# A mixture layer in 64 rounds of two 64-slot half visits in place of 79 visits of 128 slots

## The chip, the core and the metric

The kernel runs on one core of one Trainium2 chip. The metric is device time in microseconds (us) of one execution. The core has a matrix engine (TensorE, PE in the profile, with PEld for its weight loads), a vector engine (DVE), a scalar engine (ACT), GpSimd (POOL), a sequencer that here only issues transfers (SP), and 16 DMA engines that all queues share.

## The reference, cut to what matters

Two layers of attention and mixture feed-forward run over 8 x 128 tokens of width 256. The change lies in the mixture of the second layer: 32 experts of hidden width 176, 6 chosen for each token, all in float32.

```
E, H, M, TOPK = 32, 256, 176, 6          # xf: 1024 tokens x 256
combine = zeros((T, E)).at[arange(T)[:, None], topk_idx].add(topk_w)
g = einsum('th,ehm->etm', xf, gate_w)
u = einsum('th,ehm->etm', xf, up_w)
eo = einsum('etm,emh->eth', silu(g) * u, down_w)
routed = einsum('te,eth->th', combine, eo)
```

Only the chosen pairs need computing: 1024 x 6 = 6144 pairs of a token and an expert.

## The kernel before, in words

The pairs are sorted by expert into 6144 slots, which make 48 tiles of 128. An expert's slots can begin and end inside a tile, so a *visit* is one tile with one expert: 48 + 31 = 79 visits at most. In a visit all 128 slots of the tile go through the expert's weights, and a weight of zero takes the foreign slots out.

Every engine has its own program in order, written out by hand, and semaphores tie them together. For each tile POOL gathers 128 token rows from DRAM (`gather`, L525), PE turns them over (`tile_T`, L1660) and ACT copies them to a store that holds all tiles (L774). For each visit DVE copies the visit's tile out of that store (`visit_x`, L1109); PE multiplies by gate and up weights at once (`visit_gate_up`, L1670, 352 columns, two halves of the width); ACT and DVE form the hidden rows; PE turns them over (`visit_hidden_T`, L1679) and multiplies by the down weights (`visit_down`, L1689, 256 columns); ACT scales by the weight (L787), and POOL scatters the 128 rows to `pair_rows` in DRAM (`scatter`, L530). A float32 product is two PE instructions for each one in the program, so a visit has 4 of L1670 and 4 of L1689.

The expert's number is only known at run time. PE reads it with a `value_load` and indexes the gate and up weights, which lie in SBUF for all 32 experts (four quarters, loaded at L427). The down weights of a visit come from DRAM into one of three buffers (`visit_weights` on SP, L440 the `value_load`, L441 the transfer), after the visit three earlier has left the buffer:

```
def visit_weights(j):
    k = j % NW                                  # NW = 3
    if j >= NW:
        sp.wait_ge(y2_done, j - NW + 1)         # a visit_down has ended
    e = sp.value_load(visit_expert_id[...])
    sp.dma_start(wd[k][0:MC], ...)              # 176 KB
```

PE's loop runs `visit_gate_up(j + 1)`, `tile_T(j + 3)` while tiles are left, `visit_hidden_T(j)`, `visit_down(j - 1)`.

At the end SP loads the six rows of each token back (8 loads of 768 KB), DVE adds up the six (L1341) and adds the sum to the residual rows (L1344), and ACT sends each of the 8 blocks out. Ahead of the visits two tables of slots are made by small matmuls (L1646), one for tiles and one for visits. Some matmuls exist only to keep PE running (`keep_clock`, L1361, and L1396, L1397, L1401, L1558); L1396 and L1397 use 64 columns of the array each.

Of the kernel before, what the change touches and what calls it, by code (L numbers as in the profile page):

```python
# [27 lines left out]
P = 128  # L28
B, S, D = 8, 128, 256
T = B * S  # L30
# [30 lines left out]
NTILE = T * K1 // SLOTS  # L61
NV = NTILE + E1 - 1
# [6 lines left out]
NXG, NW, NY = 7, 3, 8  # L69
AHEAD = 3  # L70
SPAN = NV + E1 - 1
CODE = 32 * SLOTS
# [4 lines left out]
QUARTERS = E1 // QE  # L77
QTILES = QW // P
# [5 lines left out]
def build(nc, a, out):  # L84
    with ExitStack() as ctx:
# [21 lines left out]
        mem = sb("mem", [P, KBD_WORDS + ARENA])  # L107
        KBD = mem[:, 0:KBD_WORDS].rearrange("p (b t h s) -> p b t h s", b=B, t=KT, h=TH)
        arena = mem[:, KBD_WORDS:KBD_WORDS + ARENA]
        wq = mem[:, 0:QUARTERS * 2 * KT * QW].rearrange("p (q n m) -> p q n m", q=QUARTERS, n=2 * KT)  # L110
        wq_units = mem[:, 0:QUARTERS * 2 * KT * QW].rearrange("p (u m) -> p u m", m=M1)
        tri = sb("tri", [P, P], BF16)
        ones_bf = sb("ones_bf", [P, P], BF16)
        ones_row = sb("ones_row", [P, E1])
        token_id = sb("token_id", [P, B])
        own = sb("own", [P, 1])
        unit_steps = sb("unit_steps", [P, E1])
# [4 lines left out]
        dense_at = nc.sbuf_base  # L122
# [7 lines left out]
        assert nc.sbuf_base - dense_at >= 4 * NTILE * D  # L130
        x_all = nc.alloc_sbuf_tensor_at("x_all", [P, NTILE, KT, SLOTS], F32, offset=dense_at)
# [64 lines left out]
        quarter = 2 * KT * QW  # L196
        place = [quarter]
        hotU = [carve(mem, place, SLOTS, PG, dt=BF16) for _ in range(GROUPS_B)]
        rank_steps = carve(mem, place, SLOTS, PG, dt=BF16)
        hotW, tokW, hotV, tokV = [], [], [], []  # L200
        for _ in range(GROUPS_B):
            same = [place[0]]
            hotW.append(carve(mem, place, NTILE, PG, dt=BF16))
            tokW.append(carve(mem, same, NTILE, PG, dt=F16))
        tile_steps = carve(mem, place, NTILE, PG, dt=BF16)
        assert place[0] <= 2 * quarter, place
        place = [2 * quarter]
        for _ in range(GROUPS_B):
            same = [place[0]]
            hotV.append(carve(mem, place, NV, PG, dt=BF16))  # L210
            tokV.append(carve(mem, same, NV, PG, dt=F16))
        visit_steps = carve(mem, place, NV, PG, dt=BF16)
        after_slot = carve(mem, place, NTILE, E1 + 1, dt=BF16)
        pick_rows = carve(mem, place, K1, NV)
        picked_row = carve(mem, place, K1, NV)
        spare_rows = carve(mem, place, NV + 1)
        assert place[0] <= KBD_WORDS, place
        place = [0]
        pair_in = carve(mem, place, B, K1, D)
        pair_sum = carve(mem, place, B, D)  # L220
        assert place[0] <= QUARTERS * quarter

        place = [KBD_WORDS + router_words - KT * T]
        assert place[0] >= QUARTERS * quarter
        wd = [carve(mem, place, KT, D) for _ in range(NW)]
        xs = [carve(mem, place, KT, SLOTS) for _ in range(2)]
        assert place[0] <= KBD_WORDS + router_words
        place = [KBD_WORDS + router_words]
        ys = [carve(mem, place, D) for _ in range(NY)]
        assert place[0] <= KBD_WORDS + router_words + 8 * B * EXPERTS[1]  # L230
        place = [KBD_WORDS + router_top]
        slot_hot = carve(mem, place, SPAN, E1, dt=BF16)
        assert place[0] <= KBD_WORDS + ARENA
        place = [0]
        xg = [carve(xh[:, :, :].rearrange("p b d -> p (b d)"), place, ROW) for _ in range(NXG)]
        assert place[0] <= B * D
# [5 lines left out]
        pair_code, pair_tile, pair_rank, pair_expert = (carve(V_words, place, PAIRS, dt=U32) for _ in range(4))  # L242
        tile_bf, rank_bf, expert_bf, visit_bf = (carve(V_words, place, PAIRS, dt=BF16) for _ in range(4))
        gather_ids = carve(V_words, place, NTILE, dt=U32)
        scatter_ids = carve(V_words, place, NV, dt=U32)
        spare_ids, visit_row = (carve(V_words, place, NV) for _ in range(2))
        slot_token = carve(V_words, place, NTILE)
# [3 lines left out]
        slots_to, slots_before, code_from, last_visit, ended = (  # L251
            sb(name, [P, E1]) for name in ("slots_to", "slots_before", "code_from", "last_visit", "ended"))
        code_steps, expert_steps = (sb(name, [P, E1]) for name in ("code_steps", "expert_steps"))
        end_slot = sb("end_slot", [P, E1], U32)
        visit_expert, visit_unit = (sb(name, [P, 1]) for name in ("visit_expert", "visit_unit"))
        visit_expert_id, visit_unit_id, visit_tile_id = (
            sb(name, [P, 1], U32) for name in ("visit_expert_id", "visit_unit_id", "visit_tile_id"))
        slot_pos, top_codes = sb("slot_pos", [P, NTILE]), sb("top_codes", [P, B, 8])
        slot_weight = sb("slot_weight", [P, SPAN])
        weight = [sb(f"weight{k}", [P, 1]) for k in range(2)]  # L260
        weighed_slot = [sb(f"weighed_slot{k}", [P, E1]) for k in range(2)]
        weighed_visit = [sb(f"weighed_visit{k}", [P, E1]) for k in range(2)]
        weighed = sb("weighed", [P, E1])
# [37 lines left out]
        counts_ready, codes_ready, hotU_ready, hotW_ready, tokW_ready, slots_ready = (  # L301
            sem(n) for n in ("counts_ready", "codes_ready", "hotU_ready", "hotW_ready", "tokW_ready", "slots_ready"))
        xs_ready = sem("xs_ready")
        hotV_ready, tokV_ready, visits_ready, visits_read = (
            sem(n) for n in ("hotV_ready", "tokV_ready", "visits_ready", "visits_read"))
# [3 lines left out]
        xg_in = [sem(f"xg_in{k}") for k in range(NXG)]  # L309
        wt_in = [sem(f"wt_in{k}") for k in range(NW)]  # L310
        xs_T, xs_out, gu2_done, silu2_done, h2_done, hT2_ready, hT2_out, y2_done, ys_ready, weight_ready, slot_weighed = (
            sem(n) for n in ("xs_T", "xs_out", "gu2_done", "silu2_done", "h2_done", "hT2_ready", "hT2_out",
                             "y2_done", "ys_ready", "weight_ready", "slot_weighed"))
        placed = [sem(f"placed{k}") for k in range(NY)]
        quarter_in = [sem(f"quarter_in{k}") for k in range(QUARTERS)]
# [5 lines left out]
        pair_rows = nc.dram_tensor("pair_rows", (K1 * T + NY * SLOTS, D), F32, kind="Internal").ap()  # L321
# [15 lines left out]
        def visits_placed(k, n):  # L337

            return 16 * len(range(k, n, NY))

        def out_bank(b):

            return bank[6 if isinstance(b, int) and b == B - 1 else 7]

# [14 lines left out]
        def _(sp):  # L359
# [66 lines left out]
            def load_part(k, t):  # L426
                sp.dma_start(wq[:, k, :, t * P:(t + 1) * P],  # L427
                             a["w1"][SHARED[1] + k * QTILES + t, :, 0:GU].rearrange("p (n m) -> p n m", n=2 * KT)).then_inc(quarter_in[k], 16)

            def load_quarter(k):  # L430
                for t in range(QTILES):
                    load_part(k, t)
# [1332 lines left out]
```

## Time and profile before

| what | value |
|---|---|
| time, median of 3 runs (lowest to highest) | 577.83 us (574.97 to 579.77) |
| profiled execution, own time / span of the trace | 574.12 us / 572.4 us |
| PE, DVE, ACT, POOL busy | 504.3, 362.8, 215.2, 194.1 us |
| mean granted TensorE clock (1 is full) | 0.948 |
| visits, from the first L1670 to the end of the last L1689 | 330.7 to 536.7 us |
| from there to the end of the span | 35.7 us |

The span is the time from the first to the last instruction in the trace; a share of it by engine says how busy an engine was, not whether the end waited for it. A stage is therefore read by itself, below by windows of the span and by instructions in order of time.

### The profile page before, as it was taken

What the parts mean: (1) busy time and instruction counts of PE and PEld (TensorE: products, weight loads), DVE (VectorE), ACT (ScalarE), POOL (GpSimd) and SP (SyncE); (2) the same over time, 40 slices, a digit from 0 to 9 for tenths busy, and PEclk for the clock granted to TensorE, in tenths of its full rate; (3) what the DMA queues carried; (4) which work ended last, traced back from release to release, by engine and by line L of the source; (5) the groups of instructions that cost most, each with busy time, mean ns of one, the idle gap of its engine ahead of it and who ended that gap; (6) DMA issues with size and microseconds to landing.
All of it is one profiled execution on the core that took longest, in us unless ns stands there. A gap on an engine that the chain in (4) does not pass through costs nothing.

```text
span 572.4 us, 9486 instructions
## 1 busy us (share of the span) xinstructions
PE 504.3 (88%) x2376; PEld 360.4 (63%) x2384; DVE 362.8 (63%) x1063; ACT 215.2 (38%) x433; POOL 194.1 (34%) x191
## 2 busy tenths in 40 slices
PE   6999789999999699999889997899999999999400
PEld 2444468788887367778777765577767666677300
DVE  6699865456666977788699754344545444444298
ACT  0930045443443445566535333334434433333200
POOL 2577502000000000013331547577777744444300
PEclk9999989999999999999999599899999999999855
DMA  7322200233311000002170499965555534334491
GB/s 248 103 53 79 81 1 28 86 111 128 102 63 57 0 2 1 0 0 66 42 198 10 134 296 299 285 194 180 182 166 179 172 127 136 133 129 136 144 410 52
DMA packets 58611, 68.86 MB, mean 120 GB/s; under 512 B 6509, under 2 KB 50141, under 8 KB 58437
## 3 DMA queue, kind: packets, MB, share of 16 engines
q1 hardware_dynamic: 49253, 46.83, 26.7%
q0 software_dynamic: 6096, 17.44, 9.3%
q10 hardware_dynamic: 3216, 4.06, 2.2%
q8 instruction: 19, 0.31, 0.2%
q14 instruction: 27, 0.22, 0.1%
HBM read 55.67 MB, written 12.64 MB: 119 GB/s over the span
## 4 chain that ended last, share of the span: by engine, by line
PE 62%; DVE 19%; issue 8%; DMA 5%; POOL 2%; ACT 2%; DVEq 1%; POOLq 0%; SPq 0%
PE psum L1421 14%; PE psum L1670 12%; PE psum L1689 9%; PE psum L1441 5%; DVE mem L1341 4%; PE psum L1581 4%; DMA xh<-token_rows,V_words 4%; PE psum L1591 3%; DVE mem L876 3%; PE psum L1679 2%; PE psum L1646 2%; PE psum L1604 2%; PE psum L1361 2%; DVE mem L1234 1%; POOL pair_rows L530 1%
## 5 line engine op out<-in xcount | busy, mean ns | idle before, releaser
L1670 PE MATMUL psum<-mem 128*128 x316 | 109.5, 469 | 1.8 <-issue 0.8
L530 POOL DMA_INDIRECT pair_rows<-mem,V_words x79 | 79.8, 1010 | 73.6 <-ACT mem L787 55.3
L1689 PE MATMUL psum<-mem,V_words 88*128 88x256 f32 x316 | 82.2, 382 | 4.6 <-issue 2.8
L511 POOL TENSOR_TENSOR w_lo<-w_raw,w_hi 128x512 fp32r<-128x512 f32 (+1 forms) x13 | 13.9, 1092 | 185.7 <-ACT w_hi L626 158.0
L1670 PEld LDWEIGHTS psum<-mem 128*128 128x128 f32 x316 | 57.0, 190 | 30.1 <-issue 10.0
L787 ACT ACTIVATE mem<-psum,weight 128x256 f32<-128x256 f32 x79 | 37.5, 474 | 64.7 <-PE psum L1689 64.7
L1109 DVE COPY mem<-x_all 128x256 f32 x79 | 24.9, 315 | 58.1 <-PE psum L1670 46.1
L1689 PEld LDWEIGHTS psum<-mem,V_words 88*128 88x128 f32 x316 | 53.8, 190 | 11.1 <-issue 4.4
L525 POOL DMA_INDIRECT xh<-token_rows,V_words x48 | 50.6, 1054 | 28.0 <-DVE V_words L1035 13.0
L1421 PE MATMUL psum<-xT_hi,w_hi 128*128 128x512 f32 x120 | 49.1, 409 | 4.4 <-DVE mem L1136 2.9
L780 ACT ACTIVATE V_words<-psum 128x176 f32<-128x176 f32 x79 | 25.1, 317 | 63.4 <-PE psum L1670 63.4
L1421 PE MATMUL psum<-xT_lo,w_hi 128*128 128x512 f32 x120 | 47.3, 394 | 0.0
L1421 PE MATMUL psum<-xT_hi,w_lo 128*128 128x512 f32 x120 | 47.2, 393 | 0.0
L1101 DVE CUSTOM_DVE_ANT_0 weighed_visit<-slot_weight,mem 128x32 f32<-128x32 f32 x79 | 16.9, 213 | 35.4 <-issue 21.2
L494 POOL TENSOR_TENSOR mem<-mem 128x1024 f32 (+2 forms) x17 | 30.5, 1799 | 23.5 <-PE psum L1379 13.6
L645 ACT ACTIVATE mem<-psum 128x512 f32<-128x512 f32 x30 | 17.9, 598 | 54.2 <-PE psum L1421 54.2
L1581 PE MATMUL psum<-mem 128*128 128x512 f32 (+1 forms) x64 | 32.6, 591 | 0.5
L1591 PEld LDWEIGHTS psum<-V_words,mem 128*128 128x128 f32 x256 | 31.2, 192 | 2.9 <-issue 1.6
L1121 DVE COPY V_words<-psum 88x256 f32<-88x256 f32 x79 | 32.7, 414 | 0.2 <-PE psum L1679 0.2
L1591 PE MATMUL psum<-V_words,mem 128*128 128x17 f32 (+1 forms) x256 | 31.4, 255 | 1.3 <-ACT mem L736 1.1
L1679 PE MATMUL psum<-ident,V_words 128*88 128x128 f32 x158 | 30.4, 274 | 0.0
L731 ACT ACTIVATE mem<-mem 128x512 f32<-128x512 f32 x32 | 20.2, 630 | 27.2 <-DVE mem L1234 27.2
(222 smaller groups left out, 936.7 us busy)
## 6 DMA issues: line engine op xcount, KB each, us to landing
mem<-in_w_dram SPq DMA_DIRECT2D x79, 176.0 KB
mem<-in_w_dram SPq DMA_DIRECT2D x44, 256.0 KB, 5.9
mem<-pair_rows SPq DMA_DIRECT2D x8, 768.0 KB, 9.2
w_raw<-in_w_dram SPq DMA_DIRECT2D x13, 384.0 KB, 3.0
mem<-comb_rows SPq DMA_DIRECT2D x8, 512.0 KB, 3.6
mem<-lag_rows_dram SPq DMA_DIRECT2D x16, 128.0 KB, 2.9
pair_rows<-mem,V_words POOLq DMA_INDIRECT x79
V_words<-in_ctx_v_dram ACTq DMA_DIRECT2D x1, 1088.0 KB, 6.2
```

The source lines that it names most:

```text
L494: return pool.tensor_tensor(kv[k][:, t0 * B:t1 * B], src.unsqueeze(3).broadcast_to([P, n, A_HD, A_HD]), src.unsqueeze(2).broadcast_to([P, ...
L525: pool.indirect_dma_start(xg[k], None, token_rows, bass.IndirectOffsetOnAxis(ap=gather_ids[:, NTILE - 1 - j:NTILE - j], axis=0), bounds_ch ...
L530: pool.indirect_dma_start(pair_rows, bass.IndirectOffsetOnAxis(ap=scatter_ids[:, j:j + 1], axis=0), ys[j % NY], None, bounds_check=K1 * T ...
L787: act.activation(ys[j % NY], bank[Y_BANK[j % 2]][:, 0:D], ACT.Copy, scale=weight[j % 2][:, 0:1]).then_inc(ys_ready, 1)
L1121: dve.tensor_copy(hTs[j % 2][0:MC], bank[HT_BANK[j % 2]][0:MC, 0:KT * SLOTS].rearrange("p (c s) -> p c s", c=KT)).then_inc(hT2_out, 1)
L1421: mm = pe.matmul(bank[2 * h + g], wp[:, w], xp[:, c, x], start=m == 0, stop=m == 3 * KT - 1)
L1441: mm = pe.matmul(bank[4 + 2 * c + h], wp[:, w], hp[:, x], start=first and m == 0, stop=last and m == 2, skip_group_check=True)
L1581: pe.matmul(bank[j], qc[k][:, t, :], KBD[:, bass.ds(b, 1), t, h:h + HQ, :].rearrange("p o h s -> p (o h s)"), start=False, stop=True).then ...
L1591: mm = pe.matmul(out_bank(b)[:, c:c + C_HD + 1], PTs[j % 2][:, h, :], V[:, bass.ds(b, 1), head, :].rearrange("p o c -> p (o c)"), start=Tr ...
L1670: mm = pe.matmul(bank[GU_BANK[j % 2]][:, 0:2 * M1].rearrange("p (n m) -> p n m", n=2), xs[j % 2][:, c, :], wq_units[:, bass.ds(u + c * QE, ...
L1679: mm = pe.transpose(bank[HT_BANK[j % 2]][0:MC, c * SLOTS:(c + 1) * SLOTS], hs[j % 2][:, c * MC:(c + 1) * MC], ident[:])
L1689: mm = pe.matmul(bank[Y_BANK[j % 2]][:, 0:D], hTs[j % 2][0:MC, c, :], wd[k][0:MC, c, :], start=c == 0, stop=c == KT - 1)
```

## The change

The slots are sorted as before but cut into 96 pieces of 64. A *half visit* is one piece with one expert, 96 + 31 = 127 at most, and a *round* is two half visits: 64 rounds. A round has its own gather of 128 rows, so there is no store of tiles: ACT copies the turned rows straight to `xs`. One slot table with 64 columns replaces the two. In a round the first 64 slots use one expert's weights and the last 64 those of another, or the same. PE does each half with 64 columns of the array: the first half's weights are indexed in SBUF, gate and up in `w_gu` as before and down in `w_down`, which now holds all 32 experts. The second half's gate and up weights are copied by a transfer from `w_gu` to `w_second` (SBUF to SBUF, 128 partitions x 4 runs of 176 numbers, 352 KB), its down weights come from DRAM to `d_second` (176 KB); both have two buffers, filled by `second_weights` on SP. The gate and up weights are loaded in 16 parts of 704 KB and the down weights in 4 of 1408 KB, and five of these stand on SP between the second and the third call of `second_weights`. At the end PE adds three of the six rows of each token and DVE the other three. The filler matmuls are other ones, and the first product on POOL waits for all 8 normalised blocks.

```diff
 E1, K1, M1 = EXPERTS[1], TOPK[1], HID[1]
 SLOTS = P
-NTILE = T * K1 // SLOTS
-NV = NTILE + E1 - 1
+PARTS = 2
+SUB = SLOTS // PARTS
+NR = -(-(T * K1 // SUB + E1 - 1) // PARTS)
...
-NXG, NW, NY = 7, 3, 8
-AHEAD = 3
+NXG, NXS, NY, NW = 7, 2, 5, 2
+SPARE = 8
+AHEAD = 2
...
+            def load_gate_up(n, k):
+                src = a["w1"][SHARED[1] + k * QTILES:SHARED[1] + (k + 1) * QTILES, :, n * P:(n + 1) * P]
+                dst = w_gu[:, n, k * QW:(k + 1) * QW].rearrange("p (t m) -> p t m", m=P)
+                sp.dma_start(dst, src.rearrange("t p m -> p t m")).then_inc(gate_up_in[k], 16)
...
-            def visit_weights(j):
+            def second_weights(j):
                 k = j % NW
+                e = sp.value_load(visit_expert_id[j:j + 1, 1:2], min_val=0, max_val=E1 - 1)
+                sp.wait_ge(gate_up_in[last_expert(j) // QE], 16 * NB)
+                if j == 0:
+                    sp.wait_ge(scatter_ready, 1)
+                if j >= NW:
+                    sp.wait_ge(gu2_done, j - NW + 1)
+                sp.dma_start(w_second[k], w_units[:, bass.ds(e, NB, E1), :]).then_inc(second_in[k], 16)
                 if j >= NW:
                     sp.wait_ge(y2_done, j - NW + 1)
-                e = sp.value_load(visit_expert_id[j:j + 1, 0:1], min_val=0, max_val=E1 - 1)
-                sp.dma_start(wd[k][0:MC], down_rows[bass.ds(e * M1 + SHARED[1] * P, M1), :].rearrange("(c p) d -> p c d", c=KT)).then_inc(wt_in[k], 16)
...
+                sp.dma_start(d_second[k][0:MC], down_rows[bass.ds(e * M1 + SHARED[1] * P, M1), :].rearrange("(c p) d -> p c d", c=KT)).then_inc(wt_in[k], 16)
...
             for j in range(NW):
-                visit_weights(j)
...
+                second_weights(j)
+            for k in range(1, QUARTERS):
+                load_gate_up(3, k)
+                if k > 1:
+                    load_down(k)
+            for j in range(NW, NR):
+                second_weights(j)
...
-            for j in range(NV):
-                if j + NXG < NTILE:
+            for j in range(NR):
+                if j + NXG < NR:
                     gather(j + NXG)
...
             for b in range(B):
                 dve.wait_ge(pairs_loaded[b], 16)
-                dve.tensor_reduce(pair_sum[:, b], pair_in[:, b].rearrange("p k d -> p d k"), AX.X, ALU.add).then_inc(pairs_added, 1)
-                dve.wait_ge(x_new, 12)
+                for k in range(K1 // 2, K1):
+                    dve.wait_ge(x_new, 12 + (K1 // 2) * b + k - K1 // 2)
+                    dve.tensor_tensor(X[:, b], X[:, b], pair_in[:, b, k], ALU.add).then_inc(x_new, 1)
+                dve.wait_ge(x_new, 12 + (K1 // 2) * (b + 1))
                 dve.wait_ge(pairs_added, b + 1)
-                dve.tensor_tensor(X[:, b], X[:, b], pair_sum[:, b], ALU.add).then_inc(out_ready, 1)
+                dve.tensor_tensor(X[:, b], X[:, b], bank[b][:, 0:D], ALU.add).then_inc(out_ready, 1)
...
             def visit_gate_up(j):
-                u = pe.value_load(visit_unit_id[j:j + 1, 0:1], min_val=0, max_val=2 * KT * E1 - 3 * QE - 1)
-                pe.wait_ge(xs_ready, j + 1)
-                pe.wait_ge(quarter_in[min(j, E1 - 1) // QE], 16 * QTILES)
+                e = pe.value_load(visit_expert_id[j:j + 1, 0:1], min_val=0, max_val=E1 - 1)
+                pe.wait_ge(xs_out, j + 1)
+                pe.wait_ge(gate_up_in[last_expert(j) // QE], 16 * NB)
                 if j >= 2:
                     pe.wait_ge(h2_done, j - 1)
+                pe.wait_ge(second_in[j % NW], 16 * (j // NW + 1))
                 for c in range(KT):
-                    mm = pe.matmul(bank[GU_BANK[j % 2]][:, 0:2 * M1].rearrange("p (n m) -> p n m", n=2),
-                                   xs[j % 2][:, c, :], wq_units[:, bass.ds(u + c * QE, 2, KT * QE), :], start=c == 0, stop=c == KT - 1)
+                    for g, w in enumerate((w_units[:, bass.ds(e + c * E1, 2, KT * E1), :], w_second[j % 2][:, c:NB:KT, :])):
+                        part = slice(g * SUB, (g + 1) * SUB)
+                        mm = pe.matmul(bank[GU_BANK[j % 2]][part, 0:2 * M1].rearrange("p (n m) -> p n m", n=2),
+                                       xs[j % NXS][:, c, part], w, start=c == 0, stop=c == KT - 1)
                 mm.then_inc(gu2_done, 1)
...
+            for j in range(NR + 1):
+                if j + 1 < NR:
+                    e[j + 1] = visit_gate_up(j + 1)
+                if j + AHEAD < NR:
                     tile_T(j + AHEAD)
-                if j < NV:
+                if j < NR:
                     visit_hidden_T(j)
                 if j > 0:
-                    visit_down(j - 1)
+                    visit_down(j - 1, e.pop(j - 1))
+            keep_clock(30, 0, cmask[:].rearrange("p h s -> p (h s)"), ident_bf)
+            pe.wait_ge(ys_ready, NR)
+            for b in range(B):
+                pe.wait_ge(pairs_loaded[b], 16)
+                for k in range(K1 // 2):
+                    mm = pe.matmul(bank[b][:, 0:D], ident[:], pair_in[:, b, k], start=k == 0, stop=k == K1 // 2 - 1)
+                mm.then_inc(pairs_added, 1)
```

On SP, in the middle of the visits before: L427 loads parts of the gate and up weights, L440 waits for a `visit_down` and reads an expert's number, L441 transfers that expert's down weights.

```order
L427 DMA mem<-in_w_dram 128x4x128 x2
L440 TENSOR_LOAD visit_expert_id [waits y2_done]
L440 ISA x2
L441 ISA
L441 DMA mem<-in_w_dram 88x2x256
```

On SP, in the middle of the rounds now: L461 is the copy to `w_second`, L464 the load of `d_second`, L455 the read of the next round's expert.

```order
L461 ISA [waits gu2_done,gate_up_in1]
L461 DMA mem<-mem 128x4x176
L464 ISA [waits y2_done]
L464 DMA mem<-in_w_dram 88x2x256
L455 TENSOR_LOAD visit_expert_id
L455 ISA x2
L461 ISA [waits gu2_done,gate_up_in1]
L461 DMA mem<-mem 128x4x176
```

The new copy of each round stands behind the wait for `visit_down` of the call before it.

On PE, in the middle of the visits before, from a `visit_down` (L1689) through the next `visit_gate_up` (L1670):

```order
L1689 MATMUL psum<-mem,V_words 128x256 [waits ys_ready,wt_in0,hT2_out]
L1689 MATMUL psum<-mem,V_words 128x256
L1664 TENSOR_LOAD visit_unit_id
L1664 ISA x2
L1670 ISA [waits h2_done,quarter_in1,xs_ready]
L1670 MATMUL psum<-mem 128x352
L1670 ISA
L1670 MATMUL psum<-mem 128x352
```

On PE, at the same place now, where L1666 is `visit_down` and L1643 the next `visit_gate_up`:

```order
L1666 ISA [waits ys_ready,wt_in0,down_in0,hT2_out]
L1666 MATMUL psum<-w_down,V_words 64x256
L1666 MATMUL psum<-mem,V_words 64x256
L1666 ISA
L1666 MATMUL psum<-w_down,V_words 64x256
L1666 MATMUL psum<-mem,V_words 64x256
L1634 TENSOR_LOAD visit_expert_id
L1634 ISA x2
L1643 ISA [waits h2_done,second_in1,gate_up_in1,xs_out]
L1643 MATMUL psum<-mem 64x352 x2
L1643 ISA
L1643 MATMUL psum<-mem 64x352 x2
```

Each matmul of a visit has become two of 64 columns, and a `visit_gate_up` also waits for `second_in`, the landing of its round's copy.

On SP, ahead of the third call of `second_weights`, now (L434 and L440 are loads of gate and up and of down weights):

```order
L464 DMA down_spare<-in_w_dram 88x2x256
L434 DMA mem<-in_w_dram 128x11x128 x2
L440 DMA w_down<-in_w_dram 88x16x256
L434 DMA mem<-in_w_dram 128x11x128
L440 DMA w_down<-in_w_dram 88x16x256
L455 TENSOR_LOAD visit_expert_id
```

Five loads have moved to this place, between the calls for the rounds 1 and 2.

## Rows read from the trace of the kernel before

**Rows 1.** The page, part 1: busy time, share of the span and instructions of each engine.

```profile
PE 504.3 (88%) x2376; PEld 360.4 (63%) x2384; DVE 362.8 (63%) x1063; ACT 215.2 (38%) x433; POOL 194.1 (34%) x191
```

**Rows 2.** Windows by stage: length, busy us of five engines (instructions), PEclk, DMA share, GB/s.

```profile
334.00:358.00 24.00, 21.01 (x95) 14.66 (x96) 10.58 (x60) 8.25 (x23) 14.59 (x14) 1.00 1.08 293
358.00:455.00 97.00, 93.14 (x426) 67.10 (x425) 44.56 (x243) 38.25 (x106) 70.37 (x68) 0.98 0.64 195
536.00:572.40 36.40, 0.69 (x4) 0.26 (x2) 24.67 (x16) 0.47 (x1) 2.47 (x3) 0.55 0.54 212
```

**Rows 3.** Timeline of PE, one visit: start, length, instructions.

```profile
427.62 1.35 PE L1670 MATMUL psum<-mem 128*128 x4
428.81 0.38 PE L1660 MATMUL psum<-ident,xh 128*128 128x128 f32 x2
...
429.25 1.03 PE L1689 MATMUL psum<-mem,V_words 88*128 88x256 f32 x4
430.11 0.46 PE L1670 MATMUL psum<-mem 128*128 x1
```

**Rows 4.** Timeline of PE where two fillers use 64 columns each.

```profile
57.64 1.02 PE L1379 MATMUL psum<-mem 128*128 128x512 f32 x2
58.59 0.51 PE L1396 MATMUL psum<-mem,ident 128*64 128x352 f32 x1
...
58.94 0.46 PE L1396 MATMUL psum<-mem,ident 128*64 128x352 f32 x1
58.95 0.46 PE L1397 MATMUL psum<-mem,ident 128*64 128x352 f32 x1
59.23 0.46 PE L1396 MATMUL psum<-mem,ident 128*64 128x352 f32 x1
```

**Rows 5.** Timeline of POOL, gathers and scatters in turn.

```profile
423.29 1.03 POOL L530 DMA_INDIRECT pair_rows<-mem,V_words  x1 [0.31 <-issue]
...
425.97 1.03 POOL L530 DMA_INDIRECT pair_rows<-mem,V_words  x1 [0.31 <-ACT mem L787]
```

**Rows 6.** Timeline of all engines: a visit_down and the SP transfer behind it.

```profile
335.78 1.03 PE L1689 MATMUL psum<-mem,V_words 88*128 88x256 f32 x4
...
337.74 0.37 SPq L441 DMA_DIRECT2D mem<-in_w_dram  x1
```

**Rows 7.** Line L441 by itself: duration ns min/median/max of issuing one transfer.

```profile
L441 SPq DMA_DIRECT2D mem<-in_w_dram x79: 332/332/705, 319.6 to 532.9; - x79
```

**Rows 8.** DMA issues: count, KB each, median us from issue to landing.

```profile
w_raw<-in_w_dram SPq DMA_DIRECT2D x13, 384.0 KB, 3.0
...
out_dram<-X ACTq DMA_DIRECT2D x8, 128.0 KB, 1.8
...
xh<-token_rows,V_words POOLq DMA_INDIRECT x48, 4.1
```

**Rows 9.** Timeline of PE, its last matmuls.

```profile
535.58 1.10 PE L1689 MATMUL psum<-mem,V_words 88*128 88x256 f32 x4 [0.21 <-DVE V_words L1121]
```

**Rows 10.** Windows of 1 and 3 us, columns as in rows 2.

```profile
540.00:541.00 1.00, 0.00 (x0) 0.00 (x0) 0.00 (x0) 0.00 (x0) 0.00 (x0) 0.50 0.02 4
...
359.00:362.00 3.00, 2.81 (x9) 1.53 (x8) 1.20 (x6) 0.74 (x3) 1.83 (x2) 0.50 1.05 276
362.00:363.00 1.00, 1.00 (x4) 0.85 (x5) 0.18 (x3) 0.00 (x0) 0.24 (x1) 0.84 1.00 279
```

**Rows 11.** Timeline of PE in that stretch.

```profile
360.55 0.63 PE L1660 MATMUL psum<-ident,xh 128*128 128x128 f32 x2
360.98 0.63 PE L1679 MATMUL psum<-ident,V_words 128*88 128x128 f32 x2
```

**Rows 12.** Timeline of PE: the first two visits.

```profile
330.67 2.63 PE L1670 MATMUL psum<-mem 128*128 x8 [0.77 <-issue]
```

**Rows 13.** Timeline of DVE: the sums at the end, first and last of 8.

```profile
544.73 2.74 DVE L1341 TENSOR_REDUCE mem<-mem 128x256 f32<-128x1536 f32 x1 [9.29 <-DMA mem<-pair_rows]
...
569.81 0.42 DVE L1344 TENSOR_TENSOR X<-X,mem 128x256 f32<-128x256 f32 x1
```

More of the change, by code:

```diff
@@ L207, in build @@
[L207 to L217, printed above, removed]
+            hotV.append(carve(rows_xh, place, NR, PG, dt=BF16))
@@ new lines, in build @@
+            tokV.append(carve(rows_xh, same, NR, PG, dt=F16))
+        assert place[0] <= B * D
+        place = [0]
+        xg = [carve(rows_xh, place, ROW) for _ in range(NXG)]
+        assert place[0] <= B * D
+        place = [rows_at]
+        place_steps = carve(mem, place, SLOTS, PG, dt=BF16)
+        round_steps = carve(mem, place, NR, PG, dt=BF16)
+        pick_rows = carve(mem, place, K1, NR)
+        picked_row = carve(mem, place, K1, NR)
+        spare_rows = carve(mem, place, NR)
@@ new lines, in build @@
+        assert place[0] <= rows_at + KT * T
+        place = [rows_at]
+        slot_hot = carve(mem, place, NR, E1, dt=BF16)
+        place[0] = max(place[0], rows_at + (SLOTS + NR) * PG // 2)
+        w_second = [carve(mem, place, NB, M1)]
+        assert place[0] <= rows_at + KT * T
+        place = [KBD_WORDS + 6 * T]
+        xs = [carve(mem, place, KT, SLOTS) for _ in range(NXS)]
+        d_second = [carve(mem, place, KT, D)]
+        assert place[0] <= KBD_WORDS + 7 * T
+        d_second.append(down_spare)
@@ L218, in build @@
+        place = [KBD_WORDS + router_words]
+        ys = [carve(mem, place, D) for _ in range(NY)]
+        w_second.append(carve(mem, place, NB, M1))
+        assert place[0] <= KBD_WORDS + router_words + 8 * B * EXPERTS[1]
+        assert down_from >= place[0] and router_top <= ARENA
         place = [0]
         pair_in = carve(mem, place, B, K1, D)
-        pair_sum = carve(mem, place, B, D)
-        assert place[0] <= QUARTERS * quarter
-        place = [KBD_WORDS + router_words - KT * T]
@@ L234, in build @@
[L234 to L236 removed]
+        assert place[0] <= NB * E1 * M1
         place = [0]
@@ L1393, in _ @@
             spare = kv[0][:, 0:B].rearrange("p b j i -> p (b j i)")
[L1394 to L1401 removed]
+            keep_clock(4, 3, spare)
             pe.wait_ge(conv_out, A_HEADS)
@@ L1553, in experts @@
                 to_rows(1)
-            for _ in range(3):
-                for g in range(4):
-                    cols = slice(32 * g, 32 * g + 32)
-                    pe.matmul(bank[7][cols, 0:2 * M1], ident[:, cols], (spare, other)[g % 2][:, 0:2 * M1], start=True, stop=True)
+            keep_clock(5, 7, spare)
             transpose_norm(1, 0, XBANK[0][0])
```

409 lines of the change are left out of this document (174 added, 235 removed).

## The prediction, made before the run

> **What bounds the kernel now.** I read the page first: PE is busy 88% of the span, far ahead of the others [rows 1]. Then windows by stage, because a share is a mean over stages. From 358 to 455 us PE works 93.1 of 97 us while POOL works 70; in the last 36.4 us PE does next to nothing and DVE adds up [rows 2]. So the visits are bound by PE, and the end by what it loads and adds. The stretch 334 to 358 is the exception: 293 GB/s with a DMA share of 1.08, PE busy 21 of 24 us, because the later quarters of the weights are still arriving [rows 2].
>
> Then one visit on PE in order of time. It starts at 427.62 and the next at 430.11, a pitch of 2.49 us with no idle time: 1.19 for gate and up, 0.44 for the two kinds of turning, 0.86 for down [rows 3]. POOL's pitch for a gather and a scatter is 425.97 - 423.29 = 2.68 us [rows 5]. Read by these two alone, 64 rounds at 2.68 take 172 us against 48 visits at 2.49 and 31 without a gather, and the change would win.
>
> **What decides instead is the order of waits on SP**, and it is worked through here because everything else is small beside it. PE's order in the rounds is: gate and up of j, turning, down of j-2, gate and up of j+1. SP's order is: copy for j, wait for down of j-2, down weights of j, read the expert of j+1, copy for j+1. So the copy for j+1 is issued only after down of j-2 has ended, and the very next thing on PE is gate and up of j+1, which waits for that copy. Behind this wait on PE stand the turnings and the down of the round: nothing is left that PE could do meanwhile. Two buffers would allow the copy earlier (its own condition, that gate and up of j-1 has left the buffer, was met a whole round before), but it queues behind the wait that belongs to the down weights. Each round is therefore a sum with no overlap: PE's work plus the way from the end of a down to the landing of the copy.
>
> **The way (L).** First SP. Before, a down started at 335.78 and ended 1.03 later, at 336.81, and SP's transfer behind it began at 337.74 [rows 6]: 0.93 us for waking, reading the expert and setting registers. In the changed order the load of the down weights comes ahead of that reading: 0.33 to issue it [rows 7] and 0.10 for its registers (an estimate), 1.36 in all. Second the landing. No row shows a transfer from SBUF to SBUF. The nearest in size is 384 KB into SBUF at 3.0 us; the bounds are 1.8 (128 KB out of SBUF) and 4.1 (gathers, which share their engines with scatters) [rows 8]. I take 3.2, a little over the first, since the copy goes in runs of 704 bytes beside a scatter and a gather. Third, 0.15 for PE to wake (an estimate). L = 1.36 + 3.2 + 0.15 = 4.7 us, from 3.3 to 5.6.
>
> The Trainium skill (DMA: Bandwidth & Descriptors, Anatomy of one DMA) puts a transfer at about 2.0 us plus its bytes at 436 GB/s, most of it the wait for the receipt of the write, which is heaviest for HBM. By it the copy would land in an estimated 2.8 us and the sum below would be 25 us less; no run yet shows that price for a copy inside SBUF.
>
> **PE's work in a round.** Does a round's pair of 64-column matmuls cost one matmul or two? The fillers L1396 and L1397 have exactly this shape: they start 10 ns apart and the next pair follows 0.29 us later [rows 4], as much as a single 352-column matmul takes of a visit (1.19 / 4 = 0.30) [rows 3]. So I take one; two would add 2.05 us to a round. Going from 128 to 64 columns shows at L1379 to L1396: 58.59 instead of 57.64 + 2 x 0.43 = 58.50, so 0.09 us [rows 4], twice a round, 0.2. With the drain of the last down, a record that outlasts its pitch by 0.17, the work is 2.49 + 0.2 + 0.17 = 2.86 us at full clock.
>
> The Trainium skill (TensorEngine Tiling (Array Packing), Tiling Modes) says that a change of tiling mode drains the engine, without a price. If that were a whole drain of 0.17 instead of 0.09, the sum would be 10 us more. The row here is on the side of the smaller.
>
> But the clock will not stay full. After its last matmul (535.58 + 1.10 = 536.68) [rows 9] PE was idle, and from 540 on the granted clock is 0.50 [rows 10], the 1.2 GHz level: it fell within 3.3 us. In a round PE would sit idle for 4.7. From 359 to 362 the clock is at the low level too, after waits of the visits, and comes back in the 363rd microsecond, some 3.2 us later, with PE working nearly all the time [rows 10]. At that level a pair of turnings takes 0.43 [rows 11] where it took 0.22. So a round begins at half clock: 2 x 2.49 + 0.37 = 5.3 us if it stays there, and if the clock returns after 3.2 us or somewhat later, about 4.6. I take 4.9. The round is 4.9 + 4.7 = 9.6 us; its bounds are 4.3 + 3.3 = 7.6 and 5.3 + 5.6 = 10.9.
>
> **Start and end.** The first gate and up was at 330.67 [rows 12]. One table less shortens DVE's way there, but the first copy waits for the scatter's indices, so I leave it at 331. Between the copies for rounds 1 and 2 stand three loads of 704 KB and two of 1408 KB, 5.05 MB, which at 293 GB/s [rows 2] take 17 us; the copy for round 2 stands behind them in SP's queue. I put gate and up of round 2 at 350 (345 to 355). 62 rounds follow.
>
> At the end 35.7 us lay between the last down and the end of the span. DVE's sums ran from 544.73 to 570.23, 25.5 us [rows 13]; four adds of 0.42 a block and their waits are 2.0, 16 us for eight. The loads then have to keep up: a block of 768 KB takes 2.7 us at 293 GB/s, which would make it 21. PE's three additions cost 1.28 a block at full clock (0.43 each, half of L1689's 0.86) and 2.56 at half, again 20.5. I take 8 us off (4 to 9.5): 28. The changed fillers, a POOL with less to prepare and a later first product touch engines that are far from their bound [rows 1] or PE while it waits; I cost them at nothing, at most 3 us either way if that cover is gone.
>
> **The sum.** 350 + 62 x 9.6 + 28 = 973 us of span; the profiled execution took 1.7 more than its span (574.1 against 572.4), so 975. The median of the runs was 3.7 above the profiled execution; against that scale nothing changes. Low 350 + 62 x 7.6 + 28 + 2 = 851, high 1056.
>
> **The rivals.**
>
> *The copy is hidden* (the other side). If the copy for j+1 were under way before down of j-2 ended, as its own buffer allows, a round would be POOL's 2.68 and the whole 350 + 62 x 2.68 + 28 + 2 = 546 us, 5% faster. For it speaks that PE and POOL have the time. Against it speaks the order of SP's rows, in which nothing passes a wait. It decides from L below 0.3 us (round 3.1: 350 + 192 + 30 = 572), and every landing in the trace is over 1.8. Chance 4%.
>
> *The clock stays full.* PE then needs 2.86 and the round is 7.6: 851 us. For it: from 334 to 358 PE was idle 3 of 24 us and the clock stayed full [rows 2]. Against it: the idle time here is 4.7 of 7.6 us in every round, and 3.3 sufficed at the end. Chance 12%.
>
> *The copy lands late*, as its 512 runs collide with scatter, gather and down weights: 5.5 us where I take 3.2, round 11.9, 1118 us. Against it: all transfers of a round are some 800 KB, which at 293 GB/s take under 3 us of 9. Chance 8%.
>
> *My forecast*: low clock at the start of each round and a landing near 3.2, chance 76%.
>
> **How the numbers follow.** I predict 975. The range 848 to 1058 takes in the bounds of the round and the rival with a full clock; the two outer rivals stay outside. A measurement of this kernel tells about 1% from no change. Only the hidden copy ends faster, 0.04; within 1% is the narrow strip between it and the rest, 0.01; slower 0.95.
>
> **What would show it.** In the changed trace PE waits for `mem<-mem` ahead of L1643 some 60 times, 4 to 5 us each, and SP's line of the down weights waits for PE; PE's busy share falls under 65% and its clock shows many low slices from 350 us on; the two matmuls of a pair start within 20 ns. The landing of `mem<-mem` is 2.8 to 3.6. The end after the last down is under 31 us. I am wrong if rounds follow each other in under 5 us, if pairs take turns on PE (round near 12), or if the copy lands within 1.5 us.

## The result: 1.80 times the time of before

The changed kernel takes 1037.83 us (median of 4 runs, 1036.46 to 1039.42), the kernel before 577.0 (574.97 to 579.77): a ratio of 1.7985 with a 95% interval of 1.7935 to 1.8036. Forecast were 975 us and a range of 848 to 1058.

The page of the changed kernel: part 1, the TensorE clock of part 2, the shares of part 4's chain by engine, and two groups of part 5 with the idle time ahead of them.

```profile
PE 647.0 (62%) x2782; PEld 363.8 (35%) x2782; DVE 306.8 (30%) x838; ACT 208.4 (20%) x411; POOL 192.7 (19%) x188
...
PEclk9999999999896656666666666666666666666669
...
PE 51%; DMA 23%; SPq 11%; DVE 8%; issue 6%; ACT 1%; DVEq 0%; POOL 0%; POOLq 0%
...
L1643 PE MATMUL psum<-mem 128*64 (+1 forms) x512 | 166.2, 803 | 356.8 <-DMA mem<-mem 356.8
...
L550 POOL DMA_INDIRECT pair_rows<-mem,V_words x64 | 65.6, 1024 | 541.4 <-ACT mem L801 541.1
```

PE's share fell from 88% [rows 1] to 62%; it is not busier, the span is longer, and its own busy time grew as well, from 504 to 647 us. Ahead of the gate and up products PE waits 356.8 us for `mem<-mem`, the copy inside SBUF. POOL waits 541 us, but for ACT, which waits for PE; that long idle time is only a consequence.

The waits of two engines: what waited, for what, us in total, times, longest.

```profile
PE psum L1643 <- DMA mem<-mem: 356.8, 63, 29.0
SPq L464 <- PE psum L1666: 505.0, 62, 16.3
```

Read together, the two rows are the loop: SP stands 505 us at the load of the down weights until `visit_down` is done, PE stands 357 us until the copy, which SP issues behind that load, has landed. One round, all engines but PEld, at half way:

```profile
600.86 2.61 PE L1643 MATMUL psum<-mem 128*64 x8 [4.93 <-DMA mem<-mem]
603.41 0.69 PE L1630 MATMUL psum<-ident,xh 128*128 128x128 f32 x2
...
605.77 0.38 PE L1666 MATMUL psum<-w_down,V_words 88*64 x1
605.77 0.38 PE L1666 MATMUL psum<-mem,V_words 88*64 88x256 f32 x1
...
606.36 0.37 SPq L464 DMA_DIRECT2D mem<-in_w_dram  x1
607.52 1.03 POOL L550 DMA_INDIRECT pair_rows<-mem,V_words  x1 [7.84 <-ACT mem L801]
607.73 0.66 SPq L461 DMA_DIRECT2D mem<-mem  x1
...
612.02 1.44 PE L1643 MATMUL psum<-mem 128*64 x4 [5.87 <-DMA mem<-mem]
```

Down ends at 606.15; then nothing runs on PE until 612.02. Over the rounds between 400 and 1000 us (57 that the timeline shows whole) the mean is 10.23 us: 4.75 from the first gate and up product to the start of the last down product, 0.60 to the issue of the down load, 1.36 to the issue of the copy, 3.52 to the next gate and up product. The last down product takes 0.38 of the 0.60, so PE's work is 5.13 and the way without any work 5.10. SP's copies by themselves (ns min/median/max, then us from issue to landing):

```profile
L461 SPq DMA_DIRECT2D mem<-mem x64: 656/662/5575, 325.3 to 996.9; - x64
...
DMA to landing us min/median/max: 2.9/3.2/17.6
```

The maxima belong to the start. There SP's issue of the first copy took 5 us, while loads issued ahead of it had not yet landed, and the copy of round 2 stood behind five more:

```profile
325.33 5.16 SPq L461 DMA_DIRECT2D mem<-mem  x1
...
337.83 6.22 SPq L434 DMA_DIRECT2D mem<-in_w_dram  x2
344.09 3.14 SPq L440 DMA_DIRECT2D w_down<-in_w_dram  x1
347.28 4.34 SPq L434 DMA_DIRECT2D mem<-in_w_dram  x1
351.66 6.97 SPq L440 DMA_DIRECT2D w_down<-in_w_dram  x1
359.66 5.58 SPq L461 DMA_DIRECT2D mem<-mem  x1
```

PE's rows to these: rounds 0 and 1, and round 2 after a wait of 29 us.

```profile
343.22 4.10 PE L1643 MATMUL psum<-mem 128*64 x16 [16.28 <-DMA mem<-mem]
...
376.87 2.62 PE L1643 MATMUL psum<-mem 128*64 x8 [28.96 <-DMA mem<-mem]
```

By windows (columns as in [rows 2]), the start, a stretch of the rounds, and the end:

```profile
334.00:358.00 24.00, 4.68 (x20) 1.85 (x20) 1.22 (x7) 1.01 (x3) 0.00 (x0) 0.64 0.93 200
500.00:700.00 200.00, 102.38 (x398) 43.15 (x394) 17.40 (x80) 23.24 (x60) 39.62 (x39) 0.67 0.26 78
1010.00:1037.70 27.70, 20.20 (x80) 11.49 (x78) 13.30 (x32) 0.47 (x1) 0.98 (x1) 0.97 0.69 270
```

In the rounds PE works half the time, on a clock whose mean is 0.67, and the DMA engines are idle for three quarters: no resource is full. The last down ends at 1010.4 and the span at 1037.7, 27.3 us where 35.7 had been.

### The profile page after: what moved, and what is told of

The parts are those of the page before. It is cut to its first block, busy times and chain, and to the rows that moved or that the text cites. A ratio compares the mean times of both kernels' runs of the same rounds, so it can differ in the third digit from the quotient of the medians.

```text
span 1037.7 us, 9829 instructions
## 1 busy us (share of the span) xinstructions
PE 647.0 (62%) x2782; PEld 363.8 (35%) x2782; DVE 306.8 (30%) x838; ACT 208.4 (20%) x411; POOL 192.7 (19%) x188
## 4 chain that ended last, share of the span: by engine, by line
PE 51%; DMA 23%; SPq 11%; DVE 8%; issue 6%; ACT 1%; DVEq 0%; POOL 0%; POOLq 0%
DMA mem<-mem 21%; PE psum L1643 16%; PE psum L1666 9%; PE psum L1396 8%; SPq L455 4%; PE psum L1630 4%; SPq L464 3%; PE psum L1416 3%; PE psum L1653 3%; PE psum L1563 2%; PE psum L1553 2%; DVE mem L890 2%; DMA mem<-pair_rows 1%; PE psum L1576 1%; SPq L434 1%
## 5 line engine op out<-in xcount | busy, mean ns | idle before, releaser
L1643 PE MATMUL psum<-mem 128*64 (+1 forms) x512 | 166.2, 803 | 356.8 <-DMA mem<-mem 356.8
L1643 PEld LDWEIGHTS psum<-mem 128*64 128x64 f32 x512 | 50.1, 217 | 430.5 <-issue 430.5
L1104 DVE TENSOR_TENSOR V_words<-V_words,psum 128x176 f32<-128x176 f32 x64 | 21.6, 338 | 601.2 <-ACT V_words L794 601.2
L1666 PE MATMUL psum<-w_down,V_words 88*64 x256 | 97.5, 520 | 1.7 <-DMA down_spare<-in_w_dram 1.7
L545 POOL DMA_INDIRECT xh<-token_rows,V_words x64 | 68.1, 1064 | 33.2 <-issue 20.6
L1666 PEld LDWEIGHTS psum<-w_down,V_words 88*64 88x64 f32 x256 | 44.2, 202 | 46.6 <-issue 44.3
L1666 PE MATMUL psum<-down_spare,V_words 88*64 88x256 f32 x128 | 49.0, 522 | 0.0
L1666 PE MATMUL psum<-mem,V_words 88*64 88x256 f32 x128 | 48.3, 517 | 0.0
L1630 PE MATMUL psum<-ident,xh 128*128 128x128 f32 x128 | 43.6, 444 | 4.5 <-DMA xh<-token_rows,V_words 4.5
L1630 PEld LDWEIGHTS psum<-ident,xh 128*128 128x128 f32 x128 | 18.3, 202 | 71.5 <-issue 71.0
```

What stands on the lines that cost most here:

```text
L545: pool.indirect_dma_start(xg[k], None, token_rows, bass.IndirectOffsetOnAxis(ap=gather_ids[:, j:j + 1], axis=0), bounds_check=T - 1, oob_i ...
L1630: mm = pe.transpose(bank[XS_BANK[j % 2]][:, c * P:(c + 1) * P], xg[k][:, c * P:(c + 1) * P], ident[:])
L1643: mm = pe.matmul(bank[GU_BANK[j % 2]][part, 0:2 * M1].rearrange("p (n m) -> p n m", n=2), xs[j % NXS][:, c, part], w, start=c == 0, stop=c ...
L1666: mm = pe.matmul(bank[Y_BANK[j % 2]][part, 0:D], hTs[j % 2][0:MC, c, part], w, start=c == 0, stop=c == KT - 1)
```

## The experiments

Four questions: is it the order on SP (two experiments), how much of the round is the clock, what is the way L made of, and what would the rounds be without second weights. The kernel before ran beside each (576 to 577 us).

**The copy one round ahead.** In the loop the copy of round j + 1 now stands ahead of the down load of round j; `second_down` is the wait for `y2_done` and the load.

```diff
...
-            for j in range(NW, NR):
-                second_weights(j)
+            es = {}
+            for j in range(NW, NR + 1):
+                if j < NR:
+                    es[j] = second_weights(j)
+                if j - 1 >= NW:
+                    second_down(j - 1, es.pop(j - 1))
```

> Only the order on SyncE changes: the copy of round j+1 is issued ahead of the down load of round j, so that it no longer stands behind the wait for the down products of round j-2. Theory (the wait is one of order: the copy is issued only when the burst is over, and its latency L of 5.1 us stands in every round): the copy now has one round of cover, two rounds hold one L, the round becomes (B + L)/2 with B of 2.9 to 4 us, that is 4.0 to 4.6 us in place of 10.2, and the time 377 + 62 x 4.0 to 4.6 + 28, about 655 to 690 us. Rival A (the copy is slow by itself, 352 KB through queues that are full): the round stays above 8 us, 900 us or more. Rival B (the half clock holds the burst at 5 us): round 5.1, 720 us.

Measured: 700.03 us (698.02 to 702.04), ratio 1.215 [1.2045, 1.2253]. Nothing is removed, only two issues have changed places, and 338 us are gone. From round 2 to the last the pitch is 4.7 us, a little above the interval expected; the clock was 0.88 between 440 and 540, and PE's work, from the first gate and up product of a round to the end of the last down product, took 3.65 us in the mean, between its two sizes. Rivals A and B fall with it: neither was the copy slow, nor did the half clock hold the burst at 5.

**Two rounds ahead.** The same with `NR + 2` and `j - 2`.

> The copy of round j+2 is issued ahead of the down load of round j. Theory (order): two rounds of cover, so the latency no longer ends any wait; the round is the burst at full clock or what GpSimd and the DMA engines allow, 2.7 to 3.1 us, and the time 377 + 62 x 2.7 to 3.1 + 28, about 572 to 597 us; the late start (first gate and up at 343, third round at 377 us) stays. Rival (SBUF to SBUF copies of 352 KB, beside gathers, scatters and down loads, move too slowly): the round is 4 us or more, 650 us or more.

Measured: 611.53 us (609.8 to 617.89), 1.0643 [1.0551, 1.0734]. The start is as late as expected (round 2 at 371.94). The pitch from 440 to 570 us is 3.29, median 2.95: above what the theory gave, under the rival. Of 39 intervals 16 are over 3.2 us, the longest 4.8; the others follow PE's pace. Of the 16, 15 end in a wait for the copy, which two rounds of lead do not yet cover. PE's waits for it from 440 to 570 us (us in total, times, longest; L1651 is gate and up):

```profile
PE psum L1651 <- DMA mem<-mem: 12.0, 15, 1.5
```

**Fillers in the wait.** The order is that of the change.

```diff
                 if j > 0:
                     visit_down(j - 1, e.pop(j - 1))
+                if 0 < j < NR - 2:
+                    for _ in range(36):
+                        pe.matmul(bank[GU_BANK[j % 2]][:, 0:D], ident_bf[:], ..., start=True, stop=True)
```

> The order on SyncE stays that of the change; after each visit_down 36 products of 256 bf16 columns without a use stand ahead of the next gate and up products, some 4 us at full clock, inside the wait for the copy. Theory (a round is burst plus L, and the burst is 5.1 us instead of 2.9 because the clock has fallen in the wait before): the burst goes to 2.9, the round to about 8.0 us and the time to about 377 + 62 x 8.0 + 28, 900 us. Rival (the burst is long for another reason, the tile modes or the 64 column products): the round stays at 10.2, 1038 us. If the fillers outlast the wait, the round grows by the excess.

Measured: 912.98 us (911.24 to 914.71), 1.5845 [1.5715, 1.5974]. 36 products more in each round make the kernel 125 us faster. One round of its PE and SP:

```profile
475.38 1.41 PE L1643 MATMUL psum<-mem 128*64 x8 [1.19 <-DMA mem<-mem]
476.72 0.44 PE L1630 MATMUL psum<-ident,xh 128*128 128x128 f32 x2
...
478.32 4.10 PE L1687 MATMUL psum<-cmask,ident_bf 128*128 128x256 bf16 x36
478.60 0.37 SPq L464 DMA_DIRECT2D mem<-in_w_dram  x1
479.95 0.66 SPq L461 DMA_DIRECT2D mem<-mem  x1
483.59 0.81 PE L1643 MATMUL psum<-mem 128*64 x4 [1.17 <-DMA mem<-mem]
```

The eight gate and up products take 1.41 us where they took 2.61, with the granted clock at 1.00 (between 440 and 540) instead of 0.67. The mean round is 8.17: 2.65 to the last down product instead of 4.75, and 0.59, 1.37 and 3.55 as before. So the 2.1 us of clock and the 5.1 us of way are two separate terms, and the fillers touch only the one.

**The index read early.** SP reads the expert of round j + 1 between the copy and the down load of round j, ahead of the wait, which stands in `down`.

```diff
...
+            e = index(0)
+            for j in range(NR):
+                copy(j, e)
+                ahead = index(j + 1) if j + 1 < NR else None
+                down(j, e)
+                e = ahead
...
```

> The order of the change; SyncE reads the index of the expert of round j+1 ahead of its wait for the down products, so that between the down load and the copy nothing but the issue is left. Theory (1.36 us of L is SyncE's own, of which the load's issue is 0.36 and reading the index most of the rest): the copy is issued 0.8 to 1.0 us sooner after the down products, the round is 9.2 to 9.4 us and the time 975 to 988 us. Rival (the time between the two issues is the queue's, not the reading's): no change, 1030 to 1038 us.

Measured: 997.51 us (996.43 to 998.58), 1.7295 [1.7221, 1.7368]: 40 us less, the theory's direction and two thirds to four fifths of its size. On SP:

```profile
603.08 0.35 SPq L469 DMA_DIRECT2D down_spare<-in_w_dram  x1
603.63 0.67 SPq L463 DMA_DIRECT2D mem<-mem  x1
```

From load to copy it is now 0.57 us in the mean (1.36 before), so the reading of one register cost 0.79 in every round. The round fell by 0.67, to 9.56: the way from the last down product to the load's issue was 0.14 longer, since that product took 0.52 us in the mean (at half clock in 34 of 59 rounds) where it took 0.38 in all rounds of the change.

**Half the copy.** 176 KB in place of 352; where `c` is 1 the second half uses the weights of expert 0.

```diff
-                sp.dma_start(w_second[k], w_units[:, bass.ds(e, NB, E1), :])...
+                sp.dma_start(w_second[k][:, 0:NB:KT, :], w_units[:, bass.ds(e, KT, KT * E1), :])...
...
```

> The order of the change; the copy brings half of the units (176 KB in place of 352), and the other half of the second visit's products uses the weights of expert 0, so the output is another. Theory (L is a landing with a fixed part and a part by bytes; 128 KB took 1.8 and 384 KB 3.0 us before, 0.47 us per 100 KB; the issue took 0.66 us in place of 0.33 for a copy of this size): L falls by 0.8 to 1.2 us, the round to 9.0 to 9.4, the time to 962 to 987 us. Rival (L is all fixed latency and order): no change, 1030 to 1038 us. Rival (L goes by bytes alone): the round to 8.2, 915 us.

Measured: 1023.46 us (1019.84 to 1027.08), 1.7745 [1.7656, 1.7833], between the theory and the rival of all fixed latency, nearer to the second. The landing fell by some 0.5 us (its median from 3.25 to 2.78), and the issue not at all:

```profile
L461 SPq DMA_DIRECT2D mem<-mem x64: 656/662/5256, 323.7 to 977.9; - x64
...
DMA to landing us min/median/max: 2.3/2.8/16.8
```

From the copy's issue to the next product it is 3.00 in place of 3.52 us, of which 0.09 were lost again in PE's work and 0.20 in the last down product (0.58 us in the mean, at half clock in 44 of 55 rounds), so the round is 10.00. The copy is mostly fixed latency: its bytes at the slope of these two runs (some 0.5 us for 176 KB) are an estimated 1.0 of 3.25 us, and 2.3 stay. The Trainium skill (DMA: Bandwidth & Descriptors, Anatomy of one DMA) gives 2.0 us and bytes at 436 GB/s for a transfer issued from GpSimd, by an estimate 0.4 us for 176 KB. For this copy, issued from SP, the slope is near that, and the fixed part was larger.

**No copies.** Both parts of the second weights stand in SBUF from the start: the second half visit always uses expert 0, and SP's copies and second down loads are gone.

```diff
...
-                    for g, w in enumerate((w_units[...], w_second[j % 2][:, c:NB:KT, :])):
+                    for g, w in enumerate((w_units[...], w_units[:, c * E1:c * E1 + KT * E1 + 1:KT * E1, :])):
...
```

> The second half visit of every round uses the weights of expert 0 straight from their place, so there are neither copies nor second down loads, and the output is another. This is the round without its second weights. Theory: PE burst at full clock, or GpSimd's gather and scatter, sets the round at 2.7 to 2.9 us; the start no longer waits for copies, the first gate and up products stand near 331 us, and the time is 331 + 64 x 2.8 + 28 plus some us of waiting for the late loads, 540 to 560 us. Rival (the new rounds are slower by themselves: the half visits, the gather per round or the scatter): a round of 4 us or more, over 610 us.

Measured: 545.31 us (544.9 to 545.73), 0.9464 [0.9389, 0.9539]. Rounds follow each other every 2.79 us without a gap on PE, at 99 GB/s:

```profile
440.00:500.00 60.00, 60.00 (x434) 31.61 (x435) 17.03 (x88) 25.07 (x65) 43.51 (x43) 1.00 0.33 99
```

So half visits would be a gain, 31 us with the end's part, if the second weights cost nothing. Everything else in the changed kernel is the price of bringing them in this order.

**Late loads, in the order of the change.** The five loads stand behind the copies of rounds 2, 4, 5, 8 and 9, in `second_weights`.

```diff
...
-            for k in range(1, QUARTERS):
-                load_gate_up(3, k)
-                if k > 1:
-                    load_down(k)
...
+                if j in late:
+                    late[j]()
...
```

> The order of the change, but the five late loads (5 MB) stand behind the copies of rounds 2, 4, 5, 8 and 9, in place of all ahead of the copy of round 2. Theory (the 29 us wait of round 2 is those loads in SyncE's queue; in the rounds the DMA engines have time, 80 GB/s of 290, so that behind a copy the loads cost little): gate and up of round 2 at about 350 in place of 377 us, the first dozen rounds up to 1 us longer, the time 1010 to 1022 us. Rival (the loads are paid wherever they stand, 17 to 27 us, since copies and down loads queue behind them): 1033 to 1040 us.

Measured: 1016.93 us (1016.21 to 1017.98), 1.7631 [1.7591, 1.7671]. PE's row for round 2:

```profile
349.31 1.40 PE L1644 MATMUL psum<-mem 128*64 x8 [1.30 <-DMA mem<-mem]
```

Round 2 comes 27.6 us earlier and 21 us remain at the end. In rounds that leave the DMA engines idle the 5 MB cost some 7.

**All of the order: two ahead, index early, late loads apart.** The edits are those of the three kernels together.

> The order of two rounds ahead, with two more moves on SyncE: the index of the next expert is read while the copy before it is under way, and the five late loads (5 MB) stand between the copies of rounds 2 to 9, ahead of their first use, in place of all at once ahead of round 2. Theory (what two ahead left is the 29 us wait of round 2 behind the late loads, and SyncE's chain of reading, issuing and waiting in each round): the third round comes at about 350 in place of 373 us, the rounds go from 3.33 to 2.8 to 3.0 us, less what the late loads take from the first dozen rounds (5 MB at 280 GB/s, 18 us of DMA time, of which half shows): 575 to 592 us. Rival (the DMA engines are the bound, 250 GB/s in every round of two ahead): rounds stay at 3.3 us, and the late loads are paid elsewhere: 600 to 612 us.

Measured: 612.73 us (608.4 to 616.36), 1.063 [1.0573, 1.0687]: no faster than two ahead alone. Time and pitch are the rival's, 0.7 us over the top of its interval; its reason, that the DMA engines are the bound, is not shown (their share is 0.80 between 440 and 500 us). Round 2 stands at 347.95 instead of 371.94, but between 380 and 400 us PE works 8.75 of 20 us, where in two ahead it worked 18.22, and by the later rounds the lead is gone; their pitch is 3.28, as without the early index. What is left is neither the reading on SP nor the place of the loads. SP's own waits from 440 to 570 us show what the copy waits for now (L462 is the copy, L1657 gate and up):

```profile
SPq L462 <- PE psum L1657: 24.7, 32, 3.8
```

In 32 of some 39 rounds the copy waits for its buffer: `w_second` has two, and the copy of round j + 2 cannot start before gate and up of round j has ended. At a pitch of 2.79 us, with 1.40 for the gate and up products, this leaves an estimated 2 x 2.79 - 1.40 = 4.2 us until the copy is needed. Waking and copying take 0.22 + 3.52 = 3.7 of them by the rounds of the change, so a copy that is half a microsecond late holds PE up. A third buffer was not tried.

**Two ahead with half the copy.**

```diff
-                sp.dma_start(w_second[k], w_units[:, bass.ds(e, NB, E1), :])...
+                sp.dma_start(w_second[k][:, 0:NB:KT, :], w_units[:, bass.ds(e, KT, KT * E1), :])...
...
```

> The order of two rounds ahead, and the copy brings half of the units (176 KB); the other half of the second visit's products uses the weights of expert 0, so the output is another. Theory (with the order mended, the DMA engines are what keeps the rounds at 3.3 us instead of the 2.79 of the run without copies: some 0.82 MB a round at 250 GB/s): 176 KB less in each round leaves 0.64 MB, at 250 GB/s 2.6 us, so the rounds go to 2.8 to 2.9 us and the time to about 580 to 588 us. Rival (what is left is SyncE's order, or the collision of transfers whatever their bytes): rounds stay at 3.2 to 3.3, 606 to 613 us.

Measured: 588.51 us (586.86 to 590.15), 1.02 [1.0156, 1.0244], at the top of the theory's interval: 23 us less for 176 KB less a round, and a pitch of 2.93 after 440 us. The windows from 440 to 500 us, first two ahead:

```profile
440.00:500.00 60.00, 54.04 (x362) 25.66 (x358) 14.02 (x72) 21.05 (x55) 37.60 (x37) 0.97 0.81 247
```

and with half the copy:

```profile
440.00:500.00 60.00, 58.23 (x413) 29.50 (x409) 15.66 (x81) 24.00 (x63) 42.00 (x42) 1.00 0.72 219
```

Here bytes count, which hardly did in the order of the change. PE waits for the copy 3.1 us from 440 to 570 us, in place of 12.0. But the DMA engines were at 0.81, not full; half a copy also lands half a microsecond sooner by itself, which is about what the two buffers leave to spare, and the collisions of copy, gather, scatter and loads fall too. Which of these makes the gain was not told apart.

**The end split alone.** The visits are those of the kernel before; at the end PE adds three of the six rows, DVE the other three, behind 30 fillers.

```diff
-                dve.tensor_reduce(pair_sum[:, b], pair_in[:, b].rearrange("p k d -> p d k"), AX.X, ALU.add)...
+                for k in range(K1 // 2, K1):
...
+                    dve.tensor_tensor(X[:, b], X[:, b], pair_in[:, b, k], ALU.add)...
...
```

> The kernel before with the end split alone: TensorE adds the first three of the six rows of each token, VectorE the other three, with fillers that keep the clock; the visits stay as they were. Theory (the end of the change, 27.4 us from the last down products to the end of the span in place of 35.7, is a gain of its own that the rounds bury): 577 less 4 to 9.5 us, about 569. Rival (the end is bound by the loads of the pairs, and would have become shorter for no cause of this edit, by the other scatter): within 2 us of 577.

Measured: 570.65 us (568.71 to 572.02, 6 runs) against 576.65, 0.9887 [0.9858, 0.9917]: 6 us or 1.1% less, inside the theory's interval. This is the one part of the change that pays as it stands, and of the kernels here that leave no work out it is the fastest. Its end takes 28.5 us from the last down product, 7.2 less than before. What the end still consists of can be read in DVE's timeline of the changed kernel:

```profile
1019.12 1.34 DVE L1323 TENSOR_TENSOR X<-X,mem 128x256 f32<-128x256 f32 x3 [12.97 <-DMA mem<-pair_rows]
...
1035.11 0.42 DVE L1326 TENSOR_TENSOR X<-X,psum 128x256 f32<-128x256 f32 x1 [0.35 <-PE psum L1690]
```

DVE is through in 16.4 us in place of 25.5 [rows 13]; the first block comes almost 9 us after the last down product.

## Why the prediction was right, by its steps

**The mechanism** was as forecast, and the first two experiments show it: the copy of round j + 1 queues on SP behind a wait that belongs to other weights. Changing two places in the order takes the round from 10.23 to 4.7, and two rounds of lead to 3.3. The Trainium skill (DMA: Bandwidth & Descriptors, Anatomy of one DMA) says that a wait on a semaphore happens on the issuing sequencer, before dispatch, and that the DMA engines know no waits; SP's row of 505 us agrees.

**L** was put at 4.7 and measured 5.10. SP's part, from the end of the down products to the copy's issue, was forecast at 1.36 and took 1.58: 0.22 of waking up to the load's issue, and 1.36 from there, of which reading is 0.79. That this second figure is the forecast one to the hundredth is luck, since the 0.93 of [rows 6] in the forecast held the waking too. Landing and waking of PE took 3.52, forecast 3.35; the 3.2 taken for the landing is the median.

**PE's work** was put at 4.9 and measured 5.13. Pairs of 64 columns run together, 0 to 20 ns apart, as in [rows 4]. The clock fell in each wait as I took from [rows 10], and came back only towards the last down products; the fillers show what it cost, 2.1 us a round, and what the work is at full clock: 2.65 to the start of the last product and 0.38 for that, 3.03 (2.86 forecast), or 2.79 in a row without waits.

**The start** is the term that was sized worst: round 2 at 376.87 in place of 350. The first copy, left at 331 as if nothing were ahead of it, landed late behind loads issued before it, and round 0 came at 343.22: 12 us. From there to round 2 it took 33.7 us where the forecast had 19: the five late loads, put at 17 us and 293 GB/s, shared the queue with copies and down loads, and all of it together moved at 200 GB/s between 334 and 358 us and at 115 from 361 to 377. In the late loads' experiment round 2 comes at 349.31, though round 0 still comes at 342.92.

**The end** was forecast at 28 and took 27.3. Put together: 27 us from the start, 62 x 0.62 = 38 from the rounds, -0.7 at the end, 65 us between the 973 of the sum and the span of 1037.7. All terms but the end were too small, and together they use most of the upper half of the range.

**The rivals.** A full clock in the rounds did not come by itself; where fillers made it, the kernel took 913, not 851, since L, PE's work and the start were longer too. A late copy (5.5) did not occur outside the start. The hidden copy was put at 546 us, and the kernel without copies takes 545; that they agree is luck, since there round 2 stands at 331.52 and not at 350, and the rounds from it to the last down product take 2.97 us in the mean and not 2.68. The rival also decided less simply than I wrote. I took the wait on SP for the only thing between the change and that time. With two rounds of lead the kernel is still 6% slower than before: the copy, which then has its two buffers for a limit, is late in some rounds, and the transfers of a round share 3.3 us instead of 10. How much of the 6% belongs to the buffers and how much to the traffic is open.

## What to carry to other kernels

On an engine that issues transfers, a wait that guards one buffer holds back every transfer behind it; read the issues between two waits as a list, and ask of each who needs it soonest and whether its own condition was met long before. Where a wait of some us recurs in every round, price it twice: by itself, and by the clock it leaves to the work behind it. And before costing the mended order at the compute floor, set two things against that floor: the bytes of a round, and the time from a buffer's release to its next use against the whole way of the copy that fills it. What a slow loop hides comes to light when it gets faster.

## What the runs showed of the hardware that was not expected

Issuing the copy took SP 0.66 us with 352 KB and 0.66 with 176 KB, in 128 partitions, against 0.33 to 0.37 for the down load in 88: half the runs and half the bytes made it no cheaper. A copy inside SBUF is not quicker to land than a load: 2.8 us for 176 KB, 3.2 for 352, where 384 KB from DRAM took 3.0 [rows 8]. Reading one register on SP stands at 0.79 us in the way of what follows. And 36 extra products in a round made the kernel 12% faster, because PE entered the next burst at full clock (granted 1.00 in place of 0.67). A shorter wait alone did not help the clock: with the index read early and with half the copy PE's last product of the round was at half clock more often than in the change, which gave back 0.14 and 0.20 us of what the wait had lost.
